# Causal mask of the small query tiles: added in PSUM by VectorE in place of TensorE mask products, with the late loads queued behind the first swaps

## The chip, the cores and the metric

One Trainium2 chip, all 8 cores, one launch. Each core takes one of the 4 batch rows and one half of the 16 heads (8 heads, as 4 pairs), and later the 512 rows of the output that these heads make. The cores don't talk to each other. The metric is the device time of the slowest core in microseconds (us), median of several executions.

## The reference, cut to what matters

```python
x = layernorm(x + attention(x))     # x: (4, 1024, 128), 16 heads of 64
x = layernorm(x + ffn(x))           # 16 experts, top 2 of them, and a shared one
# attention, per batch row and head:
scores = q @ k.T / 8
scores = where(key > query, -inf, scores)     # causal
att = softmax(scores) / 8
z = att @ v                                   # heads are laid out as rows: z.reshape(b, s, h * dh)
return z.reshape(b, s, h * dh) @ proj
```

All is float32. The causal mask touches, for each tile of 128 queries, the last 128 columns of its keys only: the diagonal block.

## The kernel before, in words

**Tiles and turns.** A pair is two heads whose 64 dimensions lie in the two halves of the 128 partitions. A step `g` (0 to 31) is a tile of 128 queries of a pair: pair `g // 8`, query tile `g % 8`, which sees `(g % 8 + 1) * 128` keys. A turn is one head of a step, `turn = 2 * g + h`: 64 turns, 16 to a pair. The first four query tiles of a pair (turns 0 to 7 of its 16, up to 512 keys) are called small, the other four large. Turn 8 of a pair is its first large one.

**One turn on the engines.** TensorE makes the scores in PSUM (`ps_s`); VectorE takes the negated row maximum (`maxima`, L889); ScalarE takes the exponential with row sums (`exponentials`, L779); VectorE inverts the row sum (`reciprocals`, L895) one turn later; GpSimd scales the rows (`normalise`, L339); four turns later (`T_LAG`) TensorE transposes them (`transposes`, L560) into `ps_t`, which ScalarE and VectorE copy to `pt`, a half each (`copy_probs`, L746); from 8 turns on (`V_LAG`) TensorE multiplies by the values (`weighted_values`, L582) into `ps_z`. Each engine runs its own list in order, written out turn by turn: TensorE from L695, ScalarE from L834, VectorE from L1040, GpSimd from L439, and SyncE's (SP's) DMA issues from L282.

**Scores.** Small tiles (`scores_of_pair`, L512) make both heads at once on the two row halves of the array: three products a head, since q and k are split into a high and a low part, then the mask. Large tiles (`scores_of_head`, L530) make one head at a time with each row half taking half of the keys, for which each head must also lie in the other half of the partitions: `kq`, a swapped copy of `qk`, made by four DMAs a pair (`swap_heads`, L295). At turn 8 TensorE waits for `swapped` (L541). The mask is added in PSUM by two more products a head (`hide_future`, L503): identity times a block of -3e38 above the diagonal, 64 rows at a time, from the bf16 tile `hide` that GpSimd builds at the start (`constants`, L347).

**The other uses of TensorE between them.** `M_USES` (L82) lists uses of two PSUM banks in order: the projections of the next pair's q and k (`project`, L488, four a pair: two kinds by two chunks of 512 positions, at the turns in `QK_TURNS`), the value tiles of all heads in pair 0 (`values`, L496, turns 0 to 6, alternating between `ps_z` and `ps_m` by `v_bank`, L262), the output projections and so on. `shared` (L633) waits until the earlier use's bank was freed (`m_freed`). A q/k projection is taken from `ps_m` in two steps: ScalarE writes the high part (`take_hi`, L766, same turn), VectorE the low part (`take_lo`, L870, next turn, after that turn's copy, maximum and reciprocal), and only this frees the bank. Values are taken by VectorE (`take_values`, L883) at the start of the next turn.

**SP's queue.** It issues the early loads (L284 to L288), then five that are needed late (L289 to L293: `proj`, the rows of x, the gate and the down weights), then the two swap stages of pair 0 (each waits until that part of q and k is split), then the expert weights (L310 to L315), the swaps of pair 1, and per pair the moves of z and the swaps of the pair after next. The swaps of pair n > 1 also wait for `scores_done` of all of pair n - 2 (L298).

**After the last turn**: the output projection of the last pair, layer norm, and the experts' products, from L709.

The lines that the text speaks of: masks L507, scores L522 (small) and L544 (large), projections and values L464, value takes L887, low parts L875, maxima L891, transposes L576, swaps L304.

Of the kernel before, what the change touches and what calls it, by code (L numbers as in the profile page):

```python
# [20 lines left out]
ALU = mybir.AluOpType  # L21
# [4 lines left out]
P = 128  # L26
# [8 lines left out]
QT = S // P  # L35
# [47 lines left out]
M_AT = {}  # L83
# [41 lines left out]
def layer(nc, d, out):  # L125
    with ExitStack() as ctx:
# [6 lines left out]
        def sem(name):  # L133
            return ctx.enter_context(nc.semaphore(name))
# [91 lines left out]

        m_filled, m_hi, m_freed = sem("m_filled"), sem("m_hi"), sem("m_freed")

        swapped = sem("swapped")

        scores_done, max_done, exp_done, rinv_done, probs_done = (
            sem("scores_done"), sem("max_done"), sem("exp_done"), sem("rinv_done"), sem("probs_done"))
# [19 lines left out]
        def score_tile(g, h):  # L252
            c0 = (g % 2) * BANK if g % QT < HALF else BANK - keys_below(g)
            return ps_s[:, h, c0:c0 + (g % QT + 1) * P]
# [6 lines left out]

        def v_bank(t):  # L262

            return [ps_z, ps_m][t % 2][:, :]

        def ffn_banks(q):

# [12 lines left out]
        with nc.Block() as block:  # L280
            @block.sync
            def _(sp):  # L282

                sp.dma_start(wqk_raw[:, :, 0:P], d["w_qk"][:, :, 0:P]).then_inc(w0_in, 16)  # L284
                sp.dma_start(xraw[:, BANK:S], d["xT"][:, BANK:S]).then_inc(x_in1, 16)
                sp.dma_start(wv_raw[:, :], d["w_v"]).then_inc(wv_in, 16)
                sp.dma_start(bv[:, :], d["b_v"]).then_inc(bv_in, 16)
                sp.dma_start(wqk_raw[:, :, P:HCOLS], d["w_qk"][:, :, P:HCOLS]).then_inc(wqk_in, 16)  # L288
                sp.dma_start(pw[:, :, :], d["proj"]).then_inc(pw_in, 16)  # L289
                sp.dma_start(x_tok[:, :, :], d["x_tok"].rearrange("(n p) e -> p n e", p=P)).then_inc(late_in, 16)  # L290
                sp.dma_start(gw[:, :], d["gate_w"]).then_inc(late_in, 16)
                sp.dma_start(wd[:, 0:ROUTED, :], d["w_down"]).then_inc(late_in, 16)
                sp.dma_start(wd[:, ROUTED, :], d["ws_down"]).then_inc(late_in, 16)  # L293

                def swap_heads(n, chunk):  # L295

                    if n > 1:
                        sp.wait_ge(scores_done, 2 * QT * (n - 1))  # L298
                    sp.wait_ge(m_freed, M_OF["qk", n, 2 * chunk + 1] + 1)
                    cols = slice(chunk * BANK, (chunk + 1) * BANK)  # L300
                    kinds = slice(1 - chunk, 2)
                    for h in range(2):
                        own, other = slice(h * DH, (h + 1) * DH), slice((1 - h) * DH, (2 - h) * DH)
                        sp.dma_start(kq[other, n % 2, :, kinds, cols].bitcast(F32),  # L304
                                     qk[own, n % 2, :, kinds, cols].bitcast(F32)).then_inc(swapped, 16)

                swap_heads(0, 0)
                swap_heads(0, 1)

                sp.wait_ge(wv_split, 1)  # L310
                sp.wait_ge(wqk_split, 1)
                sp.wait_ge(lo_split, 4)
                for i in range(2):
                    sp.dma_start(wgu_raw[:, i, 0:ROUTED, :], d["w_gate_up"][i]).then_inc(wgu_in, 16)
                    sp.dma_start(wgu_raw[:, i, ROUTED, :], d["ws_gate_up"][i]).then_inc(wgu_in, 16)  # L315
                swap_heads(1, 0)
                swap_heads(1, 1)
                for n in range(NPAIR):


                    sp.wait_ge(z_done, (n + 1) * MT)
                    if n > 0:
                        sp.wait_ge(m_filled, M_OF["out", n - 1] + 1)
                    for head in range(2):
                        for odd in range(2):
                            sp.dma_start(zs[odd * DH:(odd + 1) * DH, :, head, :],
                                         zt[n % 2][head * DH:(head + 1) * DH, odd]
                                         .rearrange("p (q r) -> p q r", r=DH)).then_inc(z_moved, 16)
                    if n + 2 < NPAIR:
                        swap_heads(n + 2, 0)  # L330
                        swap_heads(n + 2, 1)
                for t in range(NPAIR):
                    sp.wait_ge(ob_done, t + 1)
                    sp.dma_start(out[t * P:(t + 1) * P, :], ob[:, t, :]).then_inc(stored, 16)
                sp.wait_ge(stored, NPAIR * 16)
# [124 lines left out]
            def _(pe):  # L460
# [51 lines left out]
                def scores_of_pair(g, heads=(0, 1)):  # L512

                    n, qt = divmod(g, QT)
                    w = (qt + 1) * P
                    hi, lo = qk[:, n % 2, 0], qk[:, n % 2, 1]
                    rows = [slice(0, DH), slice(DH, P)]
                    at_least(pe, exp_done, 2 * g - 2 if qt > 0 else 2 * g + heads[-1] - 1)
                    pe.wait_ge(m_freed, M_OF["qk", n, 1] + 1)
                    for i, (x, y) in enumerate(((hi, hi), (hi, lo), (lo, hi))):  # L520
                        for h in heads:
                            nc.tensor.matmul(score_tile(g, h), x[rows[h], 0, qt * P:(qt + 1) * P],  # L522
                                             y[rows[h], 1, 0:w], start=i == 0, stop=False)
                    if g == 0:
                        pe.wait_ge(consts, 1)
                    for version in range(2):
                        for h in heads:
                            hide_future(score_tile(g, h)[:, w - P:w], h, version)

                def scores_of_head(g, h):  # L530

# [28 lines left out]
                def transposes(g, h):  # L560

                    pe.wait_ge(probs_done, 2 * g + h + 1)
                    if (g, h) not in T_AT:
                        return
                    u = T_AT[g, h]
                    if u == 0:

                        pe.wait_ge(m_freed, M_OF["qk", 0, 3] + 1)
                    at_least(pe, evac_act, u)
                    at_least(pe, evac_dve, u)  # L570
                    at = 0
                    for head in T_USES[u][1]:
                        for kt in range(g % QT + 1):
                            for half in range(2):
                                rows = slice(half * DH, (half + 1) * DH)
                                last = nc.tensor.transpose(ps_t[:, half, at:at + DH],  # L576
                                                           probs[rows, head, g % RING, kt * P:(kt + 1) * P],
                                                           ident[rows, rows])
                            at += DH
                    last.then_inc(t_done, 1)  # L580
# [51 lines left out]

                def shared(use):  # L633

                    if use[0] != "v":
                        pe.wait_ge(m_freed, M_OF[use])
                    elif use[1] >= 2:
                        pe.wait_ge(m_freed, M_OF[use] - 1)
                    {"qk": project, "v": values, "out": project_out, "xT": transpose_rows, "logits": logits,
                     "wT": transpose_weights}[use[0]](*use[1:])  # L640
# [228 lines left out]
            def _(dve):  # L869
# [13 lines left out]
                def take_values(t):  # L883
                    dve.wait_ge(m_filled, M_OF["v", t] + 1)
                    if t == 0:
                        dve.wait_ge(bv_in, 16)
                    nc.vector.tensor_tensor(v[:, t, :], v_bank(t), bv[:, :], ALU.add).then_inc(m_freed, 1)  # L887

                def maxima(g, h):  # L889
                    dve.wait_ge(scores_done, 2 * g + h + 1)  # L890
                    nc.vector.tensor_reduce(negmax[:, h, g % RING:g % RING + 1], score_tile(g, h),  # L891
                                            AX.X, ALU.max,
                                            negate=True).then_inc(max_done, 1)
# [146 lines left out]
                for turn in range(LAST_TURN):  # L1040
                    for use in M_AT.get(turn - 1, ()):
                        if use[0] == "v":
                            take_values(use[1])
                    if turn >= T_LAG:
                        copy_probs(dve, False, *divmod(turn - T_LAG, 2))
                    if turn < TURNS:
# [3 lines left out]

                    for use in M_AT.get(turn - 1, ()):
                        if use[0] == "qk":
                            take_lo(*use[1:])
                        elif use[0] == "out":
                            first_moments(*use[1:])
                        elif use[0] == "xT":
                            rows_lo(*use[1:])
                        elif use[0] == "logits":
                            gate_logits(*use[1:])
# [83 lines left out]
```

## Time and profile before

| | us |
|---|---|
| median of 3 runs | 187.05 (186.63 to 189.53) |
| the profiled execution | 188.38 |
| its span, slowest core (core 1) | 186.1 |
| its span, fastest core | 182.4 |

The profiled execution's time lies 2.28 us above the span of its slowest core. Engines' busy shares on core 1: TensorE 87%, VectorE 65%, ScalarE 55%, GpSimd 44%. Times in the rows are in us from the start of the core's span. In a row of the timeline, what stands in brackets is the idle time of the engine just before it and what ended it; "x4" is a count of merged instructions. PE is TensorE, DVE VectorE, ACT ScalarE, POOL GpSimd, SPq SyncE's queue. The granted clock is a share of TensorE's 2.4 GHz; 0.50 is its lower level, 1.2 GHz.

### The profile page before, as it was taken

To read this page: it belongs to the slowest core of one execution; us is meant where nothing else is said; L and a number is where in the kernel's file an instruction comes from. 1 tells how busy PE (TensorE), PEld (TensorE's weight loads), DVE (VectorE), ACT (ScalarE), POOL (GpSimd) and SP (SyncE) were. 2 spreads that over 40 slices of the span, in tenths; PEclk is the share of its full clock that TensorE was granted. 3 is DMA by queue.
4 is the path that set the end of the run, shared out by engine and by line. 5 is a ranking of instruction groups with operands and counts; after the bars stand their busy time and mean duration, and the time that the engine had idled before them with its cause. 6 is when DMAs were issued, how large, how long until landed. Compare 5 with 4: busy or idle time off the path is not lost.

```text
span 186.1 us, 5371 instructions; the slowest of 8 cores (182.4 to 186.1 us)
## 1 busy us (share of the span) xinstructions
PE 162.8 (87%) x1668; PEld 119.2 (64%) x1668; DVE 121.2 (65%) x316; ACT 103.1 (55%) x246; POOL 82.4 (44%) x126
## 2 busy tenths in 40 slices
PE   5878849899999799999979999987999899997690
PEld 2465437666757576675657667566766689896590
DVE  1687706887664868767486876748795507646753
ACT  3634425778576747857674785657489514345200
POOL 7588303344572435433233548997699000100303
PEclk9999975999999999999999999999999999999999
DMA  5999970310552600054161005422000004000010
GB/s 127 211 283 206 188 217 5 63 53 0 106 126 55 156 21 0 4 111 118 48 147 37 0 4 108 121 56 64 2 0 4 0 4 113 2 4 0 0 30 28
DMA packets 15322, 13.12 MB, mean 70 GB/s; under 512 B 9280, under 2 KB 11200, under 8 KB 15296
## 3 DMA queue, kind: packets, MB, share of 16 engines
q1 hardware_dynamic: 15008, 12.53, 28.4%
q10 hardware_dynamic: 288, 0.27, 0.5%
q8 instruction: 14, 0.23, 0.5%
q14 instruction: 12, 0.10, 0.2%
HBM read 4.14 MB, written 0.26 MB: 24 GB/s over the span
## 4 chain that ended last, share of the span: by engine, by line
PE 66%; DMA 9%; issue 7%; DVE 7%; ACT 5%; SPq 1%; POOL 1%; DVEq 0%; POOLq 0%; ACTq 0%
PE ps_z L596 18%; PE ps_t L576 11%; PE ps_s L544 9%; DMA kq<-qk 8%; PE ps_m L464 6%; PE ps_s L464 5%; PE ps_s L522 5%; PE ps_m L608 4%; ACT probs L785 3%; PE ps_t L687 3%; DMA raw<-w_qk 2%; PE ps_s L507 2%; DVE qk L875 2%; SPq L304 1%; DVE pt L762 1%
## 5 line engine op out<-in xcount | busy, mean ns | idle before, releaser
L344 POOL TENSOR_SCALAR probs<-probs,rinv 128x128 f32<-128x128 f32 (+7 forms) x64 | 47.6, 746 | 59.4 <-DVE rinv L897 59.2
L891 DVE TENSOR_REDUCE negmax<-ps_s 128x1 f32<-128x128 f32 (+7 forms) x64 | 48.2, 753 | 21.4 <-PE ps_s L507 21.3
L785 ACT ACTIVATE probs<-ps_s,negmax 128x128 f32<-128x128 f32 (+7 forms) x64 | 47.7, 745 | 6.3 <-DVE negmax L891 5.6
L760 ACT COPY pt<-ps_t 128x384 f32<-128x384 f32 (+5 forms) x48 | 23.0, 480 | 31.1 <-PE ps_t L576 30.9
L596 PE MATMUL ps_z<-pt,v 128*64 128x256 f32 (+1 forms) x320 | 38.4, 368 | 1.1 <-DVE pt L762 1.1
L762 DVE COPY pt<-ps_t 128x384 f32<-128x384 f32 (+5 forms) x48 | 26.6, 553 | 11.3 <-PE ps_t L576 11.3
L576 PEld LDWEIGHTS ps_t<-ident,probs 64*128 64x128 f32 x576 | 24.2, 141 | 10.9 <-issue 9.8
L544 PE MATMUL ps_s<-qk 64*128 64x320 f32 (+3 forms) x96 | 27.7, 396 | 3.9 <-DMA kq<-qk 2.8
L576 PE MATMUL ps_t<-ident,probs 64*128 64x64 f32 x576 | 29.3, 231 | 1.4 <-DVE pt L762 1.2
L544 PE MATMUL ps_s<-kq 64*128 64x320 f32 (+3 forms) x96 | 27.4, 394 | 1.9 <-ACT probs L785 1.9
L596 PEld LDWEIGHTS ps_z<-pt,v 128*64 128x64 f32 x320 | 20.7, 136 | 10.8 <-issue 2.5
L544 PEld LDWEIGHTS ps_s<-qk 64*128 64x128 f32 x96 | 16.1, 199 | 6.3 <-issue 6.1
L464 PE MATMUL ps_m<-split 128*128 128x512 f32 x48 | 15.7, 437 | 2.7 <-DVE qk L875 2.0
L544 PEld LDWEIGHTS ps_s<-kq 64*128 64x128 f32 x96 | 16.1, 199 | 2.9 <-issue 2.6
L431 POOL TENSOR_TENSOR veps<-mv,epst 128x1 f32<-128x1 f32 x8 | 1.5, 190 | 35.3 <-DVE mv L1012 17.7
L464 PE MATMUL ps_s<-xn,split 128*128 128x256 f32 x108 | 15.6, 288 | 0.0
L522 PE MATMUL ps_s<-qk 64*128 64x128 f32 (+3 forms) x96 | 13.3, 346 | 1.4 <-DVE qk L875 0.7
L464 PEld LDWEIGHTS ps_s<-xn,split 128*128 128x128 f32 x108 | 13.8, 188 | 0.9 <-issue 0.6
L507 PE MATMUL ps_s<-hide 64*128 64x128 bf16 (+1 forms) x128 | 13.7, 212 | 0.0
L897 DVE RECIPROCAL rinv<-rowsum 128x1 f32<-128x1 f32 x64 | 10.0, 157 | 4.5 <-ACT probs L785 3.8
L785 ACT ACTIVATION_READ_ACCUMULATOR probs<-ps_s,negmax 128x1 f32 x64 | 12.8, 200 | 0.0
L522 PEld LDWEIGHTS ps_s<-qk 64*128 64x128 f32 x96 | 8.6, 186 | 5.6 <-issue 5.2
(126 smaller groups left out, 196.1 us busy)
## 6 DMA issues: line engine op xcount, KB each, us to landing
kq<-qk SPq DMA_DIRECT2D x8, 512.0 KB, 6.4
kq<-qk SPq DMA_DIRECT2D x8, 256.0 KB, 4.0
raw<-w_gate_up SPq DMA_DIRECT2D x2, 512.0 KB, 8.6
zs<-zt SPq DMA_DIRECT2D x8, 128.0 KB, 2.4
zs<-pt SPq DMA_DIRECT2D x8, 128.0 KB, 2.4
pw<-proj SPq DMA_DIRECT2D x1, 512.0 KB, 9.0
wd<-w_down SPq DMA_DIRECT2D x1, 512.0 KB, 9.1
raw<-w_qk SPq DMA_DIRECT2D x1, 384.0 KB, 7.7
```

Source lines behind the costliest of these rows:

```text
L344: nc.gpsimd.tensor_scalar(row, row, rinv[:, h, g % RING:g % RING + 1], SCALE, ALU.mult, ALU.mult).then_inc(probs_done, 1)
L464: last = nc.tensor.matmul(bank, a[x], b[y], start=i == 0, stop=i == 2 and not open_end)
L507: last = nc.tensor.matmul(tile[:, first:P], hide[rows, version, 0, :], hide[rows, version, 1, first:P], start=False, stop=version == 1)
L522: nc.tensor.matmul(score_tile(g, h), x[rows[h], 0, qt * P:(qt + 1) * P], y[rows[h], 1, 0:w], start=i == 0, stop=False)
L544: nc.tensor.matmul(score_tile(g, h)[:, keys[s]], source[s][rows[s], x, 0, qt * P:(qt + 1) * P], source[s][rows[s], y, 1, keys[s]], start=i ...
L576: last = nc.tensor.transpose(ps_t[:, half, at:at + DH], probs[rows, head, g % RING, kt * P:(kt + 1) * P], ident[rows, rows])
L596: last = nc.tensor.matmul(ps_z[h * DH:(h + 1) * DH, i0 * P:2 * P], v[:, kt, cols], pt[:, h, gm % 2, kt, i0:2, :].rearrange("p i q -> p (i ...
L760: nc.scalar.copy(dst, src).then_inc(evac_act, 1)
L762: nc.vector.tensor_copy(dst, src).then_inc(evac_dve, 1)
L785: nc.scalar.activation(probs[:, h, g % RING, 0:w], score_tile(g, h), ACT.Exp, bias=negmax[:, h, g % RING:g % RING + 1], accum_out=rowsum[: ...
L891: nc.vector.tensor_reduce(negmax[:, h, g % RING:g % RING + 1], score_tile(g, h), AX.X, ALU.max, negate=True).then_inc(max_done, 1)
L897: nc.vector.reciprocal(rinv[:, h, g % RING:g % RING + 1], rowsum[:, h, g % RING:g % RING + 1]).then_inc(rinv_done, 1)
```

## The change

1. **Masks.** In small tiles the products end the accumulation and count `scores_done`; the two mask products a head go. VectorE adds the mask in place to the diagonal block in PSUM (`hide_small`, one 128x128 `tensor_tensor` a head) and waits for its own semaphore `hidden` before the maximum. Large tiles keep their mask products. The wait for the constants moves from the first scores to the first transposes.
2. **Late loads.** The five late loads are issued behind the swaps of pair 0.
3. **Early low part.** In turns 8, 24, 40 and 56 VectorE takes the low part of the projection made at the turn before (there is one in the first three) ahead of that turn's copy, maximum and reciprocal.
4. **Value banks.** The two banks of the value tiles trade places, and the first projection of pair 1 waits for all value tiles but the last, which now lies in the other bank.
5. **Swaps of pairs 2 and 3** wait for `scores_done` of nine more heads, up to the first large head of the pair before. The low part of step 3 used to come behind that head's scores on VectorE and doesn't any more; the wait keeps the order in which the pairs' swaps count on `swapped`.

```diff
-            return [ps_z, ps_m][t % 2][:, :]
+            return [ps_m, ps_z][t % 2][:, :]
...
-                sp.dma_start(pw[:, :, :], d["proj"]).then_inc(pw_in, 16)
-                sp.dma_start(x_tok[:, :, :], d["x_tok"].rearrange("(n p) e -> p n e", p=P)).then_inc(late_in, 16)
-                sp.dma_start(gw[:, :], d["gate_w"]).then_inc(late_in, 16)
-                sp.dma_start(wd[:, 0:ROUTED, :], d["w_down"]).then_inc(late_in, 16)
-                sp.dma_start(wd[:, ROUTED, :], d["ws_down"]).then_inc(late_in, 16)
...
-                        sp.wait_ge(scores_done, 2 * QT * (n - 1))
+                        sp.wait_ge(scores_done, 2 * QT * (n - 1) + 2 * HALF + 1)
...
                 swap_heads(0, 0)
                 swap_heads(0, 1)
+
+                sp.dma_start(pw[:, :, :], d["proj"]).then_inc(pw_in, 16)
+                sp.dma_start(x_tok[:, :, :], d["x_tok"].rearrange("(n p) e -> p n e", p=P)).then_inc(late_in, 16)
+                sp.dma_start(gw[:, :], d["gate_w"]).then_inc(late_in, 16)
+                sp.dma_start(wd[:, 0:ROUTED, :], d["w_down"]).then_inc(late_in, 16)
+                sp.dma_start(wd[:, ROUTED, :], d["ws_down"]).then_inc(late_in, 16)
...
-                            nc.tensor.matmul(score_tile(g, h), x[rows[h], 0, qt * P:(qt + 1) * P],
-                                             y[rows[h], 1, 0:w], start=i == 0, stop=False)
-                    if g == 0:
-                        pe.wait_ge(consts, 1)
-                    for version in range(2):
-                        for h in heads:
-                            hide_future(score_tile(g, h)[:, w - P:w], h, version)
+                            last = nc.tensor.matmul(score_tile(g, h), x[rows[h], 0, qt * P:(qt + 1) * P],
+                                                    y[rows[h], 1, 0:w], start=i == 0, stop=i == 2)
+                            if i == 2:
+                                last.then_inc(scores_done, 1)
...
-                    if use[0] != "v":
+                    if use == ("qk", 1, 0):
+                        pe.wait_ge(m_freed, M_OF["v", QT - 1])
+                    elif use[0] != "v":
...
+                def hide_small(g, h):
+
+                    w = (g % QT + 1) * P
+                    if g == 0:
+                        dve.wait_ge(consts, 1)
+                    dve.wait_ge(scores_done, 2 * g + h + 1)
+                    block = score_tile(g, h)[:, w - P:w]
+                    nc.vector.tensor_tensor(block, block, hide[:, 0, 1, :], ALU.add).then_inc(hidden, 1)
+
                 def maxima(g, h):
-                    dve.wait_ge(scores_done, 2 * g + h + 1)
+                    if g % QT < HALF:
+                        hide_small(g, h)
+                        dve.wait_ge(hidden, 2 * (g // QT * HALF + g % QT) + h + 1)
+                    else:
+                        dve.wait_ge(scores_done, 2 * g + h + 1)
...
+                    early_lo = turn % (2 * QT) == QT
+                    if early_lo:
+                        for use in M_AT[turn - 1]:
+                            if use[0] == "qk":
+                                take_lo(*use[1:])
                     if turn >= T_LAG:
                         copy_probs(dve, False, *divmod(turn - T_LAG, 2))
...
                         if use[0] == "qk":
-                            take_lo(*use[1:])
+                            if not early_lo:
+                                take_lo(*use[1:])
```

## Rows read from the trace of the kernel before

**Rows 1.** View of the cores: span and mean granted TensorE clock.

```profile
core 1: 186.1 us, clock 0.982
...
core 4: 182.8 us, clock 0.997
core 5: 183.0 us, clock 0.997
```

**Rows 2.** View of the waits, TensorE of core 1: total, times, longest.

```profile
PE ps_s L544 <- DMA kq<-qk: 2.8, 1, 2.8
PE ps_m L464 <- DVE qk L875: 2.0, 3, 0.7
...
PE ps_m L464 <- DVE v L887: 0.7, 1, 0.7
```

**Rows 3.** Timeline, core 1's TensorE, turns 8 and 16: start us, us, what.

```profile
26.47 0.60 PE L544 MATMUL ps_s<-qk 64*128 64x320 f32 x1 [2.76 <-DMA kq<-qk]
...
44.44 0.53 PE L522 MATMUL ps_s<-qk 64*128 64x128 f32 x3
```

**Rows 4.** Windows, core 1, turn 8: PE, PEld, DVE, ACT, POOL busy; clock.

```profile
26.40:30.50 4.10, 3.97 (x30) 3.48 (x31) 2.57 (x5) 1.27 (x3) 0.69 (x1) 0.50 0.14 46
```

**Rows 5.** The page's part 6: issue, count, KB, median us to landing.

```profile
kq<-qk SPq DMA_DIRECT2D x8, 512.0 KB, 6.4
```

**Rows 6.** View of the DMA of core 1, 9 to 28 us.

```profile
kq<-qk SPq DMA_DIRECT2D x2, 512.0 KB, 12.2
```

**Rows 7.** Timeline of core 0's TensorE.

```profile
23.94 0.87 PE L596 MATMUL ps_z<-pt,v 128*64 128x256 f32 x8
24.74 0.41 PE L544 MATMUL ps_s<-qk 64*128 64x320 f32 x1
...
40.86 0.53 PE L522 MATMUL ps_s<-qk 64*128 64x128 f32 x3
...
48.59 0.26 PE L507 MATMUL ps_s<-hide 64*128 64x128 bf16 x4
48.78 1.08 PE L596 MATMUL ps_z<-pt,v 128*64 128x256 f32 x8
...
58.48 0.93 PE L464 MATMUL ps_m<-split 128*128 128x512 f32 x3 [0.66 <-DVE qk L875]
```

**Rows 8.** View of the lines by shape, VectorE of core 1.

```profile
L887 DVE TENSOR_TENSOR v<-ps_m,bv 128x512 f32<-128x512 f32 x4 | 2.7, 678 | 0.1
...
L905 DVE TENSOR_TENSOR x1pre<-ps_m,x_rows 128x128 f32<-128x128 f32 x4 | 1.1, 282 | 0.9 <-PE ps_m L608 0.9
...
L928 DVE TENSOR_REDUCE logit<-ps_m 128x32 f32<-128x64 f32 x2 | 0.5, 225 | 0.8 <-PE ps_m L622 0.8
```

**Rows 9.** Timeline of core 1's VectorE: a dependent and an independent pair.

```profile
118.16 0.23 DVE L928 TENSOR_REDUCE logit<-ps_m 128x32 f32<-128x64 f32 x1
118.50 0.19 DVE L930 TENSOR_REDUCE nmax<-logit 128x2 f32<-128x32 f32 x1
...
121.97 0.15 DVE L897 RECIPROCAL rinv<-rowsum 128x1 f32<-128x1 f32 x1
122.03 0.17 DVE L941 TENSOR_REDUCE esum<-ex 128x2 f32<-128x32 f32 x1
```

**Rows 10.** Windows of core 0: pair 0's small turns, and pair 1's.

```profile
11.50:24.70 13.20, 12.07 (x87) 7.86 (x87) 10.91 (x27) 6.17 (x20) 9.34 (x11) 1.00 1.03 258
40.86:55.87 15.01, 15.01 (x175) 9.81 (x170) 9.28 (x26) 9.70 (x28) 7.33 (x11) 1.00 0.34 76
```

**Rows 11.** Timeline of core 0's VectorE: pair 0's small turns, and turn 24.

```profile
13.31 0.28 DVE L891 TENSOR_REDUCE negmax<-ps_s 128x1 f32<-128x128 f32 x1
...
22.75 0.41 DVE L762 COPY pt<-ps_t 128x256 f32<-128x256 f32 x1
...
56.78 0.82 DVE L891 TENSOR_REDUCE negmax<-ps_s 128x1 f32<-128x640 f32 x1 [1.12 <-PE ps_s L507]
...
57.60 0.73 DVE L875 SCALAR_TENSOR_TENSOR qk<-ps_m,bqk,qk 128x512 fp32r<-128x512 f32 x1
```

More of the change, by code:

```diff
@@ L227, in layer @@
         m_filled, m_hi, m_freed = sem("m_filled"), sem("m_hi"), sem("m_freed")
-        swapped = sem("swapped")
+        swapped, hidden = sem("swapped"), sem("hidden")
         scores_done, max_done, exp_done, rinv_done, probs_done = (
@@ L566, in transposes @@
                     if u == 0:
+                        pe.wait_ge(consts, 1)
                         pe.wait_ge(m_freed, M_OF["qk", 0, 3] + 1)
```

## The prediction

> **What bounds the kernel now.** I read the cores first. The slowest, core 1, spans 186.1 us at a mean clock of 0.982; core 5 spans 183.0 and core 4 182.8, both at 0.997 [rows 1]. So part of the time belongs to some cores only. The waits of core 1's TensorE name it: 2.76 us, once, for the swapped copy `kq` [rows 2], at turn 8 of pair 0, where the timeline shows the products start at 26.47 [rows 3]. In the window behind that wait the clock is 0.50, which is the lower of its two levels [rows 4]; before it TensorE had stood still for the 2.76. What that cost is read by comparing two cores over the same work, from turn 8 to turn 16: core 0, which doesn't wait, goes from 24.74 to 40.86, in 16.12 [rows 7]; core 1 from 26.47 to 44.44, in 17.97 [rows 3]. The lower clock cost 1.85. Without both, core 1 would span 186.1 - 2.76 - 1.85 = 181.5. Core 5 waits 2.0 at this place and keeps its clock; core 4 does not wait at all, so 182.8 is what the other cores leave.
>
> Apart from this, TensorE bounds the stages of pairs 1 to 3. Pair 1's small turns (40.86 to 55.87 on core 0) show it busy for 15.01 of 15.01 us, VectorE for 9.28; in pair 0's small turns it is 12.07 and 10.91 of 13.20 [rows 10]. Between these lie TensorE's waits for VectorE to free `ps_m`: 2.0 in three for low parts, 0.7 in one for a value tile [rows 2].
>
> **Late loads behind the swaps.** Ahead of the swaps of pair 0 the queue now holds the five late loads, 1.35 MB by the shapes of their tiles (512 + 256 + 8 + 512 + 64 KB). The last swap stage of 512 KB takes 12.2 there on core 1 [rows 6], against a median of 6.4 over all pairs [rows 5]. The swaps' issue doesn't move, since it waits for VectorE's low parts. With 6.4 in place of 12.2 they land 5.8 earlier, against a wait of 2.76. So the wait goes with 3 us to spare, and the halved clock behind it: 3.3 on the slowest core (186.1 to 182.8). The five issues and their transfers move behind the swaps on SP, and with them, by less than the swaps' own bytes (1.5 MB), the expert weights that follow. All these are issued before turn 8 (24.74) and are no larger than what lands in 6 to 12 us in the rows just named, so I expect them by turn 16 (40.86). Their first readers are GpSimd at turn 23 (gate), TensorE at turn 27 (`proj`), VectorE at turn 28 and GpSimd at turn 46. If that cover were gone, what is late would be the first output projection, not a stage of pair 0.
>
> **Masks off TensorE.** In pairs 1 to 3 the four products of a small tile hold TensorE from 48.59 to 48.78, 0.19 [rows 7]; the five places a pair give 0.05 to 0.21, together 0.83. Not all is kept: at turn 18 the transposes wait for VectorE's copy of turn 17, which sits behind the reciprocal and low part of turn 16 and doesn't move, so the 0.2 saved before it is lost. I take 0.6 a pair, 1.8 in all.
>
> **Masks on VectorE.** The trace has no VectorE operation that writes to PSUM. The nearest row is the 128x128 add of a PSUM tile and an SBUF tile, 0.282; below it stands a 128x64 reduction from PSUM with 0.225, above it the 128x512 add with 0.678 [rows 8]. I take 0.28, as the shape and the operands are those of the first. The maximum must wait for the add: of two dependent VectorE operations the second starts 0.11 behind the end of the first (118.16 + 0.23 to 118.50), while two independent ones overlap by 0.09 (121.97 + 0.15 to 122.03) [rows 9]. So each small maximum comes c = 0.28 + 0.11 = 0.39 later, with ends at 0.34 and 0.79. Behind it queue the reciprocal, the copies, the value takes; ScalarE waits for the maximum, TensorE for the copies and for `ps_m`.
>
> The Trainium skill, "VectorE: DVE Perf Modes", section "The DRAIN you can't avoid", says that a semaphore after each VectorE operation costs nothing, as the next one waits for the pipe to empty anyway. The trace doesn't agree: 0.09 of overlap without the wait, 0.11 of gap with it. By the rule the add would cost its 0.28 alone.
>
> In pairs 1 to 3 there is room: VectorE idles 15.01 - 9.28 = 5.73 over eight small tiles, 0.72 each, against 0.39. The exponentials have more than a microsecond before TensorE asks for them. So nothing is charged there; the cover is gone at c = 0.72.
>
> In pair 0 there is less. From its first maximum (13.31) to the copy at 22.75 [rows 11] VectorE runs 23 operations with about 1.0 idle. Seven adds come in between: 7 x 0.39 = 2.7. Idle time and waits that end as before absorb 1.0 to 1.3, so the copy is some 1.5 late, at 24.25, done at 24.66. The first weighted values need it and start at 23.94 now; they start at about 24.8 to 24.95, and turn 8's products, now at 24.74, 0.85 to 1.0 later. The value-bank edit removes the 0.7 wait for the last value tile, but what is late next is this copy, so it brings nothing of its own.
>
> **Early low part.** In turn 24 TensorE's next projection waits 0.66 until 58.48 [rows 7] for a low part that runs from 57.60 [rows 11], behind the turn's maximum and reciprocal, though ScalarE's high part is done well before. VectorE idles 1.12 ahead of that maximum, waiting for the scores [rows 11]; the low part (0.73) fits there. The chain of exponentials that follows hangs on this projection, so I count 0.66 in each of pairs 1 and 2 (turns 24 and 40). In pair 0 (turn 8) the same gives back about 0.7 of the 0.85 to 1.0. Pair 0 then nets a loss of 0.25, with ends at a gain of 0.15 and a loss of 1.0. The added wait of the swaps of pairs 2 and 3 sits on SP behind the moves of z, ends with turn 8's scores, and its data is wanted some 16 turns later: nothing.
>
> **Sum.** From core 4's 182.8: masks 3 x 0.6 = 1.8, low parts 2 x 0.66 = 1.3, pair 0 +0.25: 182.8 - 2.85 = 179.95. The profiled execution lies 2.28 above its span (188.38 - 186.1), so 182.2: 6.2 under the profiled execution, 4.85 (2.6%) under the median of 187.05. That median lies 2.0 above 182.8 + 2.28, which fits runs in which some core waits for the swap, though less than in the profiled one.
>
> **Rivals.**
> - *The swap is not what sets the median.* The runs without a profile show no waits; if their slowest core is slow for another reason, only 2.85 comes off: 187.05 - 2.85 = 184.2. For it: core 4 has no such wait, the median is 1.3 under the profiled run. Against: 2.0 need another cause.
> - *VectorE binds in the small turns of all pairs.* The idle 0.72 is a mean, and its pieces lie in front of waits. Then the 1.8 of the masks is lost and pair 0 loses 0.4 more: 184.4. For it: the copy at turn 18, already so. Against: placed one by one into the timeline, the adds fit in front of the waits for scores and transposes, that one copy excepted.
> - *The wait for the add costs nothing.* Then c = 0.28, seven adds push pair 0's copy by 0.75 less, of which 0.5 reaches TensorE: 181.7. Against: the dependent pair of rows 9. The skill's rule named above is this one.
> - *Slower: adding in PSUM costs as much as the widest add.* c = 0.68 + 0.11 = 0.79: pair 0 pays 8 x 0.40 = 3.2; in pairs 1 to 3, if half of the room of 0.33 can be used, 24 x (0.79 - 0.555) = 5.6: 182.2 + 8.8 = 191.0. By the same sum the whole gain of 4.85 is gone at c = 0.67. For it: no row writes to PSUM. Against: both nearest rows go by the columns.
>
> **Chances.** Forecast 0.55, swap not in the median 0.18, VectorE binds 0.14, free wait 0.08, slower 0.05. The forecast's own range, 181.0 (all 0.83 of each pair's masks kept, pair 0 at its better end, rounded) to 183.6 (pair 0 at its worse end, one low part lost); the range for 8 in 10 reaches to both middle rivals with a microsecond to spare: 181.0 to 185.4. Two per cent, about what a measurement of this kernel can tell from no change, is at 183.3 and 190.8. Faster: most of the forecast (0.50), the free wait, and a little of the middle rivals, 0.61; slower 0.04; the rest, 0.35, between.
>
> **What would show it.** In the profile after: no wait for `kq`, no clock of 0.50 around turn 8, and cores' spans within about 1 us of 180; an add of 0.28 and a maximum 0.11 behind it; pair 0's turn 8 a little later than now on a core that didn't wait; no wait of 0.66 at turns 24 and 40; TensorE without new idle time in turns 16 to 24. An add above 0.5, TensorE waits for VectorE's copies in pairs 1 to 3, or a median still 2 us above the largest span plus 2.28 would make it wrong.

## The result, and the profile after

| | before | after |
|---|---|---|
| median, us | 187.23 (186.63 to 189.53) | 184.42 (184.26 to 185.19) |
| ratio, 95% interval | 1 | 0.987 (0.983 to 0.991) |
| profiled execution, us | 188.38 | 184.26 |

The change takes 1.3% off, 2.8 us, within the two per cent that were called no change; the forecast was 182.2, 4.85 less than before. A few executions, up to 201 us long, in which some cores of a die run at a lower granted clock, are left out of the ratios here and below. The view of the cores after, as [rows 1]:

```profile
core 0: 182.3 us, clock 0.997
...
core 5: 182.6 us, clock 0.995
```

The gap between the cores is gone, and so is the wait for `kq`. But no core is near 180: core 0, which never waited for the swap, takes 182.3 where it took 182.4. The page's part 6, as [rows 5], and core 5's DMA from 9 to 30 us, as [rows 6], show the swap at its usual time, with the five late loads behind it:

```profile
kq<-qk SPq DMA_DIRECT2D x8, 512.0 KB, 6.3
```

```profile
kq<-qk SPq DMA_DIRECT2D x2, 512.0 KB, 6.4
```

The view of the waits of core 5's TensorE, as [rows 2]: total, times, longest.

```profile
...
PE ps_z L595 <- POOL probs L345: 0.9, 1, 0.9
PE ps_m L465 <- DVE v L888: 0.8, 2, 0.6
PE ps_z L595 <- DVE pt L763: 0.7, 2, 0.4
PE ps_z L465 <- DVE v L888: 0.5, 2, 0.3
...
PE ps_m L465 <- DVE xn L933: 0.4, 1, 0.4
...
PE ps_m L621 <- DVE xn L933: 0.3, 1, 0.3
```

Two of these were not there before: `xn`, once at a projection and once at the gate's logits. Where they and the others lie, the timeline of core 5's TensorE tells, as [rows 3, 7]:

```profile
20.64 0.94 PE L465 MATMUL ps_m<-split 128*128 128x512 f32 x3 [0.59 <-DVE v L888]
...
25.05 0.87 PE L595 MATMUL ps_z<-pt,v 128*64 128x256 f32 x8 [0.41 <-DVE pt L763]
25.85 0.41 PE L542 MATMUL ps_s<-qk 64*128 64x320 f32 x1
...
27.40 0.38 PE L542 MATMUL ps_s<-kq 64*128 64x320 f32 x1 [0.37 <-ACT probs L786]
...
58.36 0.97 PE L465 MATMUL ps_m<-split 128*128 128x512 f32 x3
...
80.03 0.93 PE L465 MATMUL ps_m<-split 128*128 128x512 f32 x3 [0.40 <-DVE xn L933]
...
112.17 0.59 PE L621 MATMUL ps_m<-gs,xn 128*128 128x32 f32 x4 [0.32 <-DVE xn L933]
```

In pair 0 TensorE waits for VectorE's value takes and its copy; at turn 24 (58.36) the wait of 0.66 is gone; in pairs 2 and 3 stand the two new waits. VectorE's adds themselves, by lines and shape as [rows 8], and one add with its maximum in core 5's timeline, as [rows 9, 11], with the copy of turn 7 and the early low part of turn 24:

```profile
L897 DVE TENSOR_TENSOR ps_s<-ps_s,hide 128x128 f32<-128x128 f32 x32 | 9.3, 292 | 4.4 <-PE ps_s L523 4.3
```

```profile
22.73 0.29 DVE L897 TENSOR_TENSOR ps_s<-ps_s,hide 128x128 f32<-128x128 f32 x1
23.12 0.69 DVE L905 TENSOR_REDUCE negmax<-ps_s 128x1 f32<-128x512 f32 x1
...
24.39 0.41 DVE L763 COPY pt<-ps_t 128x256 f32<-128x256 f32 x1
...
56.62 0.75 DVE L876 SCALAR_TENSOR_TENSOR qk<-ps_m,bqk,qk 128x512 fp32r<-128x512 f32 x1 [0.21 <-ACT qk L777]
57.32 0.82 DVE L905 TENSOR_REDUCE negmax<-ps_s 128x1 f32<-128x640 f32 x1
```

An add is 0.292, and the maximum starts 0.10 behind its end (22.73 + 0.29 to 23.12). The windows of the small turns of pairs 0, 1, 2 and 3 on core 5, as [rows 10] (stretch; its length, then busy PE, PEld, DVE, ACT, POOL; clock):

```profile
11.88:25.85 13.97, 12.24 (x71) 7.32 (x71) 12.84 (x36) 5.97 (x19) 8.32 (x10) 1.00 0.90 227
...
41.68:56.41 14.73, 14.73 (x160) 9.33 (x155) 11.13 (x34) 9.79 (x27) 7.32 (x10) 1.00 0.34 76
73.28:88.62 15.34, 14.88 (x161) 9.40 (x155) 11.25 (x35) 10.07 (x28) 5.10 (x8) 1.00 0.32 73
105.48:120.78 15.30, 13.74 (x161) 9.04 (x155) 11.57 (x39) 9.25 (x27) 12.04 (x18) 1.00 0.33 74
```

Pair 0 is VectorE's now: 12.84 busy of 13.97. Pair 1 is still all TensorE's and shorter, 14.73 for 15.01. In pair 2 TensorE has 0.46 idle, where it had none.

### The profile page after: what moved, and what is told of

Same layout as the page of the kernel before. It is cut to its first block, busy times and chain, and to the rows that moved or that the text cites. A ratio compares the mean times of both kernels' runs of the same rounds, so it can differ in the third digit from the quotient of the medians.

```text
span 182.6 us, 5309 instructions; the slowest of 8 cores (180.7 to 182.6 us)
## 1 busy us (share of the span) xinstructions
PE 161.0 (88%) x1604; PEld 116.4 (64%) x1604; DVE 128.6 (70%) x348; ACT 103.7 (57%) x246; POOL 82.4 (45%) x126
## 4 chain that ended last, share of the span: by engine, by line
PE 62%; issue 12%; DVE 11%; ACT 6%; POOL 4%; DMA 2%; DVEq 1%; POOLq 0%; ACTq 0%
PE ps_z L595 16%; PE ps_s L542 9%; PE ps_t L575 9%; PE ps_m L465 6%; PE ps_s L465 5%; PE ps_s L523 4%; PE ps_m L607 4%; ACT probs L786 3%; PE ps_t L688 3%; DMA raw<-w_qk 2%; DVE pt L763 2%; DVE negmax L905 2%; POOL split L423 1%; DVE ps_s L897 1%; POOL probs L345 1%
## 5 line engine op out<-in xcount | busy, mean ns | idle before, releaser
L575 PEld LDWEIGHTS ps_t<-ident,probs 64*128 64x128 f32 x576 | 23.4, 138 | 10.8 <-issue 9.5
L575 PE MATMUL ps_t<-ident,probs 64*128 64x64 f32 x576 | 28.7, 229 | 1.3 <-DVE pt L763 1.2
L542 PE MATMUL ps_s<-kq 64*128 64x320 f32 (+3 forms) x96 | 26.0, 376 | 3.0 <-ACT probs L786 2.6
L542 PE MATMUL ps_s<-qk 64*128 64x320 f32 (+3 forms) x96 | 26.3, 379 | 0.8 <-ACT probs L786 0.8
L542 PEld LDWEIGHTS ps_s<-kq 64*128 64x128 f32 x96 | 15.1, 186 | 4.4 <-issue 4.1
L542 PEld LDWEIGHTS ps_s<-qk 64*128 64x128 f32 x96 | 15.1, 186 | 2.9 <-issue 2.7
L897 DVE TENSOR_TENSOR ps_s<-ps_s,hide 128x128 f32<-128x128 f32 x32 | 9.3, 292 | 4.4 <-PE ps_s L523 4.3
L523 PEld LDWEIGHTS ps_s<-qk 64*128 64x128 f32 x96 | 8.6, 186 | 5.0 <-issue 4.6
```

The lines of the kernel that those rows point to most:

```text
L523: last = nc.tensor.matmul(score_tile(g, h), x[rows[h], 0, qt * P:(qt + 1) * P], y[rows[h], 1, 0:w], start=i == 0, stop=i == 2)
L542: nc.tensor.matmul(score_tile(g, h)[:, keys[s]], source[s][rows[s], x, 0, qt * P:(qt + 1) * P], source[s][rows[s], y, 1, keys[s]], start=i ...
L575: last = nc.tensor.transpose(ps_t[:, half, at:at + DH], probs[rows, head, g % RING, kt * P:(kt + 1) * P], ident[rows, rows])
L897: nc.vector.tensor_tensor(block, block, hide[:, 0, 1, :], ALU.add).then_inc(hidden, 1)
```

## The experiments

The intervals of the ratios are up to a per cent to either side, wider than most differences sought. So each kernel is read by its stretches: from the first product of a stage to that of the next in TensorE's timeline, the median of eight cores. Single cores agree within 0.15 from turn 8 to turn 56, mostly within 0.03; ahead of turn 8 the start scatters by 0.8 to 3 us, so that half a microsecond in the first column means little without the waits in the traces, and from turn 56 on they differ by 0.1 to 0.3 (by 2.6 with VectorE in pair 1 alone, by 1.1 with the 36 memsets). The kernel with all masks back was run twice; its two rows differ by 0.13 in the tail and by 0.03 at most in the stretches before it.

| kernel | turn 8 at | 8-16 | 16-24 | 24-32 | 32-40 | 40-48 | 48-56 | 56-end | span |
|---|---|---|---|---|---|---|---|---|---|
| swaps only | 24.42 | 16.11 | 15.04 | 17.44 | 15.28 | 17.34 | 15.09 | 61.35 | 182.1 |
| masks only | 26.29 | 16.12 | 14.73 | 17.44 | 15.33 | 17.34 | 15.40 | 61.77 | 184.4 |
| after | 25.24 | 15.83 | 14.73 | 16.87 | 15.34 | 16.85 | 15.30 | 61.81 | 181.9 |
| masks back | 23.93 | 15.57 | 15.04 | 16.87 | 15.28 | 16.76 | 15.17 | 61.37 | 180.0 |
| masks back, again | 24.04 | 15.57 | 15.04 | 16.87 | 15.28 | 16.76 | 15.14 | 61.50 | 180.1 |
| no small masks | 22.75 | 15.56 | 14.73 | 16.88 | 14.92 | 16.78 | 14.94 | 61.35 | 178.0 |
| TensorE in pair 0 | 24.04 | 15.56 | 14.73 | 16.87 | 15.17 | 16.77 | 15.34 | 61.78 | 180.2 |
| VectorE in pair 1 | 23.90 | 15.56 | 14.73 | 16.87 | 15.28 | 16.76 | 15.58 | 62.44 | 181.1 |
| rows first | 24.04 | 15.57 | 14.73 | 16.87 | 14.89 | 16.77 | 15.54 | 61.75 | 180.2 |
| masks back, 66 memsets | 23.82 | 15.56 | 15.03 | 16.87 | 15.27 | 16.76 | 15.49 | 62.02 | 180.8 |
| after, 1 memset | 25.47 | 15.82 | 14.73 | 16.88 | 15.33 | 16.87 | 15.67 | 61.73 | 182.5 |
| VectorE in pairs 1, 2 | 23.74 | 15.57 | 14.73 | 16.87 | 14.90 | 16.76 | 15.23 | 61.37 | 179.2 |
| the same, 36 memsets | 23.81 | 15.56 | 14.72 | 16.86 | 14.89 | 16.76 | 15.28 | 61.68 | 179.5 |

The theory I started from: the late loads give the whole gain, and masks and low parts together net nothing. The rivals were the prediction's own.

**Swaps only.** The kernel before with one edit:

```diff
-                sp.dma_start(pw[:, :, :], d["proj"]).then_inc(pw_in, 16)
...
                 swap_heads(0, 1)
...
+                sp.dma_start(pw[:, :, :], d["proj"]).then_inc(pw_in, 16)
...
```

> Only the late loads are moved behind the swaps; all else is as before. Theory (this part carries the whole gain of the median, the mask and low-part edits together net nothing): 184.2 to 184.9, as the kernel after (184.42), no wait for kq on any core, turn 8 of core 0 again at 24.7 in place of 25.6. Rival (the wait for the swap is not what sets the median): 186.5 to 187.1, although the wait is gone from the trace.

185.51 against 187.86 beside it, ratio 0.987 (0.978 to 0.997). In the profiled execution no core waits for `kq`, and the largest span is 182.9; in the other three it is 182.3 to 184.1. This part alone gives about what the whole change gives; the rival, that the swap doesn't set the median, falls. The expected 184.9 was missed by 0.6.

**Masks only.** The kernel before with the masks' part of the change:

```diff
+                    nc.vector.tensor_tensor(block, block, hide[:, 0, 1, :], ALU.add).then_inc(hidden, 1)
```

> Only the masks of the small tiles go to VectorE; loads, value banks, low parts and the swaps' wait are as before. Theory (TensorE gains 0.3 a pair by it, not 0.6, and pair 0 loses about 1.2 before turn 8): on a core that does not wait for kq, turn 8 comes at 25.9 to 26.3 and the span is 0 to 1 longer than before; on a core that waits for kq pair 0's loss lies inside that wait; the median 186.5 to 187.8. Rival (the masks are worth 0.6 a pair, and pair 0's loss is what the forecast said, 0.85 to 1.0): 185.3 to 186.3.

186.77, ratio 0.997 (0.993 to 1.002). Turn 8 comes at 26.29, 1.87 behind the swaps-only kernel; by then the swap has landed, and only core 0 still waits for it, 0.4. What turn 8 waits for instead, in core 4's TensorE timeline, is the bank of a value tile:

```profile
25.06 0.92 PE L464 MATMUL ps_m<-split 128*128 128x512 f32 x3 [0.97 <-DVE v L885]
25.91 0.87 PE L594 MATMUL ps_z<-pt,v 128*64 128x256 f32 x8
26.71 0.41 PE L541 MATMUL ps_s<-qk 64*128 64x320 f32 x1
```

So the masks alone cost some 2 us on an undisturbed core (184.4 for 182.4 of core 0 before), and the value-bank edit was worth more than nothing. In after turn 8 comes 1.05 earlier, but so do the first scores (10.50 for 11.51), and the late loads differ too. By the waits ahead of turn 8, means of the cores, TensorE waits 2.1 for value takes with the masks alone and 1.0 in after, where 0.4 for the copy of turn 7 comes instead: some 0.7.

**Masks back on TensorE.** The kernel after, minus its masks' part:

```diff
-                    nc.vector.tensor_tensor(block, block, hide[:, 0, 1, :], ALU.add).then_inc(hidden, 1)
+                    for version in range(2):
+                        for h in heads:
+                            hide_future(score_tile(g, h)[:, w - P:w], h, version)
```

> The kernel after with the masks of the small tiles back on TensorE; late loads behind the swaps, value banks and the early low part stay. Theory (VectorE's adds cost more than TensorE's mask products): 183.0 to 183.7, faster than after by 0.7 to 1.4; turn 8 of core 0 at 24.2 to 24.7. Rival 1 (the masks do pay on VectorE, the early low part does not): 184.6 to 185.5, slower than after. Rival 2 (low part and masks each net nothing): 184.2 to 184.6, as after.

183.01, ratio 0.974 (0.964 to 0.984); the spans are 1.9 under after's. Against swaps only, turn 8 is 0.49 earlier, though its first scores start 0.7 later: the wait of 0.66 for a value tile, which every core shows with swaps only, is gone on six cores and 0.19 on two (the value banks, with TensorE's masks). And the large turns of pairs 0, 1 and 2 are 0.54, 0.57 and 0.58 shorter (the low parts). The theory's first half, that low parts and masks net nothing, holds only as a sum: 2.1 is gained by low parts and value banks and 1.9 lost by the masks.

**No masks on small tiles.** From after, the add is taken out; this leaves the causal mask of the four small query tiles of each pair out of the computation.

```diff
-                    if g % QT < HALF:
-                        hide_small(g, h)
```

> The kernel after without any mask on the small tiles, on either engine: the causal mask of the four small query tiles of each pair is left out. The difference to the kernel with these masks on TensorE is what they cost there, the difference to after what they cost on VectorE. Theory (0.3 a pair on TensorE, VectorE's adds more than that): 181.8 to 182.5, 1.0 to 1.4 under the kernel with the masks back on TensorE, and 1.9 to 2.6 under after. Rival (0.6 to 0.83 a pair on TensorE, as the forecast took it): 2.4 to 3.3 under the kernel with the masks back on TensorE.

181.72, ratio 0.968 (0.961 to 0.976). This prices both sides. Masks on TensorE cost 0.31, 0.36 and 0.23 in pairs 1 to 3, 0.90 in all. Masks on VectorE cost nothing in pair 1, 0.42 + 0.07 in pair 2, 0.36 in pair 3, and 0.46 in the tail. (Ahead of turn 8 the two kernels' starts differ by 0.9, so pair 0 is left to the next runs.) Why TensorE's price is less than half of the 0.83 a pair that the masks stand alone is seen at turn 20 in TensorE's timeline of core 0, first with masks back, then in after:

```profile
46.84 0.79 PE L523 MATMUL ps_s<-qk 64*128 64x384 f32 x6
47.47 0.26 PE L508 MATMUL ps_s<-hide 64*128 64x128 bf16 x4
47.66 1.08 PE L597 MATMUL ps_z<-pt,v 128*64 128x256 f32 x8
```

```profile
48.42 0.79 PE L523 MATMUL ps_s<-qk 64*128 64x384 f32 x6
49.13 1.08 PE L595 MATMUL ps_z<-pt,v 128*64 128x256 f32 x8
```

From scores to values it is 0.82 with the masks and 0.71 without: of the 0.19 that the masks stand alone, 0.08 is needed anyway before a product of another shape starts. The Trainium skill, "TensorEngine Tiling (Array Packing)", section "Key Properties", says that changing the tiling mode drains the engine. The rows agree with that, but only show the 0.08, not its reason.

**TensorE in pair 0**, VectorE in pairs 1 to 3, from after:

```diff
+PE_PAIRS = (0,)
...
-                    if g % QT < HALF:
+                    if g % QT < HALF and g // QT not in PE_PAIRS:
```

> The kernel after, with the masks of the small tiles on TensorE in pair 0 and on VectorE in pairs 1 to 3. Theory (VectorE's price lies mostly in pair 0, about 1.3 to 1.5 up to turn 10; in pair 1 its adds save 0.31, in pairs 2 and 3 they cost 0.05 and 0.15 net): first scores to turn 8 and turn 8 to 16 as in the kernel with all masks back on TensorE (turn 8 at 23.9, then 15.57), pair 1's small turns 14.73, pair 2's 15.33, pair 3's 15.3; 182.5 to 183.2, under after by 1.2 to 1.9. Rival (pair 0 is not dearer than the others; what is lost is lost in each pair): 183.8 to 184.1, under after by 0.3 to 0.6.

183.03, ratio 0.975 (0.965 to 0.986). Turn 8 is at 24.04 and the stretch behind it 15.56, as with all masks back: the adds of pair 0 cost some 1.2 + 0.27. (The first scores of after start 0.9 earlier in the median, so the 1.2 may be too small; TensorE's waits for VectorE ahead of turn 8 are 1.4 in after and 0.02 here, means of the cores.) What the adds gain in pairs 1 and 2, 0.31 and 0.11, is given back in pair 3 and the tail, 0.17 and 0.41.

Pair 2 was expected at 15.33, as in after, and comes at 15.17, though its work is the same. TensorE's wait for `xn` there, 0.40 in after, is shorter (core 5):

```profile
77.89 0.93 PE L466 MATMUL ps_m<-split 128*128 128x512 f32 x3 [0.23 <-DVE xn L942]
```

VectorE's program is 18 records shorter here. So of the 0.42 that the adds cost after in pair 2, 0.17 goes with the length of this program (see the last section).

**VectorE in pair 1 only**, `PE_PAIRS = (0, 2, 3)`.

> The kernel after, with the masks of the small tiles on VectorE in pair 1 alone and on TensorE in the others. Theory (in pair 1 VectorE has room for them, and TensorE's products are worth 0.31 there): spans 0.3 under those of the kernel with all masks back on TensorE (180.0 median over the cores), 182.4 to 182.9. Rival (any adds on VectorE end up in the time): 183.0 to 183.5.

185.51, ratio 0.988 (0.979 to 0.998): a miss, and above the rival's range too. Pair 1 gains its 0.31, but pair 3's small turns are 15.58 for 15.17 and the tail 62.44 for 61.37, though there VectorE's work is that of the kernel with masks back. Only its program is longer. In pair 3 a copy of VectorE starts 0.41 behind the wait that it follows, and TensorE's wait for the copy is 1.38 in place of 0.88, which covers the difference. In the tail TensorE waits up to 1.5 for the moves of z, which land later here, and longer on some cores than on others.

**66 memsets.** Masks back, and VectorE's program made as long as after's:

```diff
+                for i in range(40):
+                    nc.vector.memset(pad[:, i:i + 1], 0.0)
```

(and 26 more ahead of the first low parts).

> The kernel with all masks back on TensorE, with 66 one-column memsets of an unused tile added to VectorE's program ahead of the first low parts, where it waits for other engines: as many instructions as the adds and their waits are. Theory (the 0.4 that after and the masks-only kernel lose in the tail is VectorE waiting for its own instructions at a place that moves with the length of its program): from the first large turn of pair 3 to the end 61.7 to 61.9 in place of 61.37, and a gated multiply near the end starts 0.4 behind ScalarE's silu in place of 0.1. Rival (the tail is late because the adds leave VectorE or GpSimd late): 61.3 to 61.4, as without the memsets.

183.18 in its one execution. Turn 8 doesn't move, but pair 3 is 0.32 longer, by a wait for a low part, and the tail 0.65, of which 0.27 is a wait for the moves of z (mean of the cores). The gated multiply is late as in after; ScalarE's silu and VectorE's multiply behind it, with the memsets (core 0):

```profile
166.60 0.38 ACT L820 ACTIVATE raw<-ps_s 128x256 f32<-128x256 f32 x1 [0.36 <-PE ps_s L466]
```

```profile
167.44 0.42 DVE L996 TENSOR_TENSOR probs<-raw,ps_s 128x256 f32<-128x256 f32 x1 [1.56 <-ACT raw L820]
```

The silu ends at 166.98, the multiply starts 0.46 later. So the adds' lateness is not needed for it; 66 idle instructions do the same. Counting VectorE's records in the trace, semaphore waits among them, this multiply is number 699 from 0, here and in after.

**Rows first.** As with TensorE in pair 0, and VectorE takes the low part of the transposed rows (`xn`) ahead of the add:

```diff
+                        if use[0] == "xT":
+                            rows_lo(*use[1:])
                     if turn < TURNS:
                         maxima(*divmod(turn, 2))
```

> As the kernel with the masks on TensorE in pair 0 and on VectorE in pairs 1 to 3, and VectorE takes the low part of the transposed rows ahead of the turn's add and maximum, not behind them. Theory (the adds cost pairs 2 and 3 only the waits for this low part, 0.40 at turn 35 and 0.32 at turn 51): pair 2's small turns 14.9 to 15.0, pair 3's 14.9 to 15.0, spans 0.6 to 0.7 under the kernel without this edit; 181.8 to 182.5, the fastest so far of those that compute all. Rival (another wait takes their place, the exponentials' or GpSimd's): 182.4 to 183.2, within 0.2 of the kernel without this edit.

182.78, ratio 0.976 (0.968 to 0.984); the spans don't move (180.2). Pair 2 does what the theory says, 15.17 to 14.89. Pair 3 goes the rival's way, 15.34 to 15.54. The reciprocal that follows the maximum with its add and the rows is later now, and GpSimd, which has expert weights to split behind it, carries that on until TensorE waits for it, on core 0 (GpSimd's row, then TensorE's):

```profile
109.50 0.37 POOL L346 TENSOR_SCALAR probs<-probs,rinv 128x128 f32<-128x128 f32 x1 [1.05 <-DVE rinv L920]
```

```profile
114.08 0.97 PE L524 MATMUL ps_s<-qk 64*128 64x512 f32 x6 [0.80 <-POOL probs L346]
```

With all masks back GpSimd's wait at that place is 0.58.

**After, with one memset** at the start of VectorE's program:

> The kernel after, with a single one-column memset of an unused tile added at the start of VectorE's program, where it waits for its first load. In every kernel so far with more than 699 records of VectorE, record 699 (counted from 0) starts 0.40 behind the semaphore ahead of it, where 0.05 is usual; in after that record is the gated multiply that ends last in the tail. With one instruction more, record 699 is the semaphore wait ahead of this multiply, which waits 1.5 for ScalarE anyway. Theory (a stall of 0.4 sits at fixed numbers of VectorE's stream, 443 and 699): the multiply starts 0.1 behind the silu, and from the first large turn of pair 3 to the end 61.4 in place of 61.81. Rival (the tail is late because of what the adds left late): 61.8, as in after. Time 183.7 to 184.2 by the theory, 184.2 to 184.6 by the rival; pair 3's small turns may move by up to 0.4, as record 443 moves too.

185.27, ratio 0.994 (0.990 to 0.998). Silu and multiply, core 5:

```profile
167.59 0.38 ACT L818 ACTIVATE raw<-ps_s 128x256 f32<-128x256 f32 x1 [0.38 <-PE ps_s L466]
```

```profile
168.07 0.42 DVE L1007 TENSOR_TENSOR probs<-raw,ps_s 128x256 f32<-128x256 f32 x1 [1.23 <-ACT raw L818]
```

The multiply follows by 0.10 (in after by 0.45: from 167.79 + 0.38 to 168.62). At this place the theory holds to the number. The time does not follow; it lies above the ranges of theory and rival. Record 443 is now a copy of pair 3, 0.4 late (15.67 for 15.30), and the last output projection waits 0.2 to 0.35 more for its moves of z, which land after 3.1 in place of 2.4. The tail comes out 61.73, not 61.4.

**VectorE in pairs 1 and 2**, `PE_PAIRS = (0, 3)`, rows first; and the same with 36 memsets.

> The masks of the small tiles on VectorE in pairs 1 and 2 and on TensorE in pairs 0 and 3; the low part of the transposed rows ahead of the add. Theory: pair 1's small turns 14.73, pair 2's 14.89, pair 3's 15.1 to 15.2, the rest as with all masks on TensorE, but for the stall at record 699, which falls on the weighted multiply near the end: up to 0.3 in the tail; spans 179.4 to 179.8 median over the cores, 181.7 to 182.5. Rival (an add saved on TensorE comes back as a wait elsewhere): 180.0 and above, 182.5 to 183.2.

> The same with 36 one-column memsets of an unused tile at the start of VectorE's program, so that its records 443 and 699 fall where VectorE then waits for another engine for more than a microsecond. Theory: tail 61.35 to 61.4, pair 3's small turns 15.1 to 15.2, spans 179.2 to 179.5 median over the cores, 181.5 to 182.2, the fastest of all that compute everything. Rival (longer program, no gain): as the kernel without the memsets or later by 0.3 to 0.6.

> The kernel after with the masks of all small tiles back on TensorE once more, beside the mixed kernels: 182.6 to 183.2, spans 180.0 median over the cores; 0.5 to 0.8 behind the kernel with the 36 memsets by the theory, level with it by the rival.

182.65, ratio 0.981 (0.975 to 0.986), without memsets; 182.91, 0.980 (0.976 to 0.984), with them; 182.95, 0.983 (0.977 to 0.989), with all masks back. Without memsets every stretch is within 0.03 of what was expected, and the median span, 179.2, is the shortest of those that compute everything, 0.9 under the kernel with all masks back (180.1 here). But its time lies in the rival's range, 0.15 above the theory's, and the times can't tell the three apart. The memsets were a miss, 0.7 above the theory's range. Record 699 fell on another gated multiply, where it cost little (TensorE waits 1.58 for these products, 1.55 without memsets); the tail is longer by the moves of z, which are late as in the run before. All three beat before; beside them after, with its one memset, took 185.27.

## Why the prediction was wrong, step by step

It put the undisturbed core 2.85 lower; it came 0.2 lower. Median span from swaps only to after, in us:

| term | forecast | measured |
|---|---|---|
| masks off TensorE, pairs 1 to 3 | -1.8 | -0.90 |
| adds on VectorE, pairs 1 to 3 | 0 | +0.85 |
| low parts, turns 24 and 40 | -1.3 | -1.15 |
| pair 0, all edits | +0.25 | +0.54 |
| tail | 0 | +0.46 |
| sum | -2.85 | -0.20 |

- **Late loads**: right. The wait for the swap and the lower clock behind it are gone (two cores of after still run at 0.50 for 3.4 us, but from about 12, ahead of turn 8); the largest span of the profiled execution is 182.9 by this edit alone, 182.8 was forecast.
- **Masks off TensorE, 0.6 a pair**: mis-sized; 0.31, 0.36 and 0.23. I took the time that the products stand alone in the timeline and cut it for one lost wait; part of it was needed anyway (0.08 of 0.19 at turn 20).
- **The add, c = 0.39**: right, 0.29 + 0.10. The Trainium skill, "VectorE: DVE Perf Modes", section "The DRAIN you can't avoid", says that a semaphore after each VectorE operation costs nothing extra. The trace speaks against this here again: the maximum that waits starts 0.10 behind the add's end.
- **"So nothing is charged there"**: the step that failed; 0.85 was to be charged. The mean room of 0.72 was enough in pair 1, where VectorE's list holds little else. In pair 2 the rows' low part stands behind an add and TensorE wants it 0.40 earlier (undone by rows first; 0.17 of it by the length of the program); in pair 3 TensorE waits 0.33 for the rows' low part (its 0.31 for GpSimd there is 0.26 without any mask). The rival "VectorE binds in the small turns of all pairs", 184.4, hit the time; its mechanism holds in three pairs of four, but the number is partly luck: it holds neither the tail's 0.46 nor the shorter time above the span, below, which nearly cancel.
- **Pair 0**: the copy of turn 7, forecast at 24.25, runs at 24.39; turn 8 is 0.82 later, 0.85 to 1.0 was forecast. But the early low part gives back 0.28, not 0.7, as the exponentials behind it are late too (0.37 at 27.40); without the adds it gives 0.54. And that the value-bank edit "brings nothing of its own" was wrong: it takes off a wait of 0.66 without the adds and, with them, some 0.7 by the waits.
- **Low parts of turns 24 and 40**: right, 0.57 and 0.58 for 0.66.
- **Tail**: not in the forecast at all. Of its 0.46, the 0.38 at the gated multiply is shown to hang on the length of VectorE's program. Why the moves of z land after 2.4 in some programs and 3.1 in others stays open.
- **Time above the span**: taken over as 2.28; it is 1.65 to 1.69 in the four executions of after. It is 1.63 to 1.86 in every kernel whose VectorE program is longer than that of before, the one with 66 memsets too (1.68), and 1.75 to 2.31, mostly above 2.0, in the kernels that keep its 694 records. So the spans missed by more than the times show, and a tail that is longer by the program's length is mostly given back here: the 66 memsets made the median span 0.8 longer and the one execution 0.17. Why is not shown.

## What to carry to other kernels

Work moved to an engine with idle time is free only where the first thing behind it in that engine's list, a low part or a reciprocal here, still comes before its reader asks: go through these list entries stage by stage, not by the mean room. Price a removed operation by the start-to-start time of its neighbours, not by its own duration. And compare stretches between fixed milestones rather than medians, with padding of the same length as a control, before a difference of half a microsecond is laid to the edit. Hold the stretches against the time all the same: part of what a span loses can come back outside it.

## What the runs showed of the hardware that was not expected

VectorE loses 0.4 at fixed places of its program. Its records in the trace are counted from 0, semaphore waits among them. In all fourteen profiles, eight cores each, an operation starts more than 0.25 behind both the wait and the operation ahead of it only at records 59, 187, 315, 443, 571 and 699, which are 128 apart; behind a wait, 0.04 is usual. At record 699 it is 0.40 on every core in five kernels (after, masks only, 66 memsets, TensorE in pair 0, rows first). The kernel before has 694 records and never comes to 699; after has 760.

Where such a record is itself a wait that lasts, as at 699 with one memset more, or comes while the engine is busy, nothing is lost. A wait that is long over comes late itself: in after that is record 315, ahead of the rows' low part in pair 2, which starts 0.56 behind the maximum ahead of it, and 0.41 with TensorE in pair 0 (core 5). Record 443 is the late copy of pair 3 with VectorE in pair 1, and with 66 memsets the wait ahead of pair 3's late low part.

The profile also lists DMA packets of the kind "instruction". In the five kernels one of them starts 0.64 to 0.96 behind record 699; in after, core 1, where the record starts at 166.69, the DMA view from 167 to 168 has it:

```profile
q14 instruction: 1, 0.01, 3.3%
```

That VectorE loses the time over its next instructions fits the even spacing, the memsets and these packets. It is argued and not shown: the packets are not told apart by engine, start behind the loss, and with one memset come only 2 to 4 us behind it.
